# Value products of a cross-attention moved from the odd steps to the end of the even steps

### Which function is being tuned?

```python
q = (x @ Wq + bq).reshape(B, N, NUM_HEADS, HEAD_DIM)
k = (y @ Wk + bk).reshape(B, M, NUM_HEADS, HEAD_DIM)
v = (y @ Wv + bv).reshape(B, M, NUM_HEADS, HEAD_DIM)
scores = jnp.einsum('bnhd,bmhd->bhnm', q, k) * scale
attn = jax.nn.softmax(scores, axis=-1)
out = jnp.einsum('bhnm,bmhd->bnhd', attn, v).reshape(B, N, IMAGE_DIM)
h = jax.nn.relu(out @ W1 + b1)
return h @ W2 + b2
```

### What was edited?

The quad of value products is issued behind the third transpose group of the even steps (0, 2, 4, 6) instead of between the second scores and the second transpose group of the odd steps. The last quad of a batch thereby moves from step 1 of the next batch to its step 0, ahead of the transpose of the reciprocals, and the load of the next keys and values into that buffer waits for that transpose alone instead of for the spread of step 1.

```diff
             for b in range(2, B):
-                sp.wait_ge(otx_full, 2 * (b - 2) + 2)
+                sp.wait_ge(otx_full, 2 * (b - 2) + 1)
                 load_kv(b, b % 2)
...
             def xattn_tensor(b, prev, nxt, e):
                 for p in range(NP):
-                    owner, last_pair = (prev, NP - 1) if p == 0 else (b, p - 1)
+                    owner, last_pair, side = (prev, NP - 1, 1 - e) if p == 0 else (b, p - 1, e)
...
                     if b is not None:
                         scores(b, 2 * p + 1, e)
                     if owner is not None:
-                        if p == 1 and prev is not None:
-                            pe.wait_ge(otx_free, prev * 2 + 1)
-                            values_quad(prev, KD - 1, 1 - e)
-                        elif p % 2 and p > 1:
-                            if p == 3:
-                                wait(pe, ox_norm, b)
-                            values_quad(b, p // 2 - 1, e)
                         transpose_group(owner, last_pair, 1)
                         if p == 1 and prev is not None:
                             sums_spread(prev)
                             pe.wait_ge(otx_free, prev * 2 + 2)
                         transpose_group(owner, last_pair, 2)
-                    elif p == 1 and prev is not None:
-                        pe.wait_ge(otx_free, prev * 2 + 1)
-                        values_quad(prev, KD - 1, 1 - e)
+                        if p % 2 == 0:
+                            if p == 2:
+                                wait(pe, ox_norm, b)
+                            values_quad(owner, last_pair // 2, side)
```

### Where does the old version spend its time?

The page is one execution under the profiler, slowest core; times in us unless marked ns, Lnnn a source line. Parts: engine busy times, 40 slices in busy tenths (PEclk is TensorE's granted clock), DMA queues, the critical chain, the costliest instruction groups (busy, mean ns, idle before and its releaser), DMA issues.

```text
span 2241.0 us, 27121 instructions
## 1 busy us (share of the span) xinstructions
PE 2050.9 (92%) x9777; PEld 1339.3 (60%) x9777; DVE 1495.9 (67%) x2013; ACT 866.7 (39%) x1362; POOL 105.3 (5%) x166
## 2 busy tenths in 40 slices
PE   5999999989999888999999989898999999969986
PEld 2455455556665588777777854674666665534443
DVE  2899998777678436999999442643566661156674
ACT  2533333211211235888888411321555552111221
POOL 0000000011010003000000200000100000000000
PEclk9999999999999899999999999669999999979998
DMA  5556653632331307999999410004112110300000
GB/s 194 180 173 174 193 174 119 226 117 83 120 106 57 125 1 267 359 362 363 365 360 359 156 57 0 1 0 181 53 55 106 53 54 1 155 0 5 10 8 8
DMA packets 89051, 301.39 MB, mean 134 GB/s; under 512 B 11352, under 2 KB 30540, under 8 KB 70412
## 3 DMA queue, kind: packets, MB, share of 16 engines
q1 hardware_dynamic: 80620, 276.48, 34.5%
q0 software_dynamic: 8352, 23.87, 3.2%
HBM read 252.50 MB, written 47.81 MB: 134 GB/s over the span
## 4 chain that ended last, share of the span: by engine, by line
PE 73%; DVE 12%; issue 9%; ACT 4%; POOL 1%; DMA 1%; SPq 0%; DVEq 0%; ACTq 0%
PE PS L963 7%; PE PS L1069 6%; PE PS L836 6%; PE PS L745 5%; PE PS L756 4%; PE PS L859 3%; PE PS L975 3%; PE PS L1086 3%; DVE ARENA L1590 3%; PE PS L840 3%; DVE ARENA L1574 3%; PE PS L890 2%; PE PS L1041 2%; PE PS L1048 2%; PE PS L935 2%
## 5 line engine op out<-in xcount | busy, mean ns | idle before, releaser
L1760 DVE TENSOR_TENSOR SPLIT<-REST,SPLIT 128x1024 fp32r<-128x1024 f32 x244 | 295.1, 1224 | 31.8 <-ACT SPLIT L1220 20.8
L1220 ACT ACTIVATE SPLIT<-REST 128x1024 fp32r<-128x1024 f32 x244 | 256.3, 1060 | 59.9 <-PE PS L863 37.5
L963 PE MATMUL PS<-ARENA 128*100 128x361 f32 x512 | 182.5, 480 | 5.0 <-issue 4.7
L836 PE MATMUL PS<-SPLIT 128*128 128x512 f32 x640 | 172.3, 391 | 1.5 <-issue 1.5
L1348 ACT ACTIVATE SQ<-PS,ARENA 100x722 f32<-100x722 f32 x128 | 110.6, 864 | 145.3 <-DVE ARENA L1953 145.3
L1953 DVE TENSOR_REDUCE ARENA<-PS 100x1 f32<-100x722 f32 x128 | 116.4, 910 | 72.0 <-PE PS L963 71.5
L1069 PE MATMUL PS<-ARENA 128*128 128x512 f32 (+1 forms) x336 | 137.1, 569 | 0.7 <-ACT ARENA L1406 0.7
L836 PEld LDWEIGHTS PS<-SPLIT 128*128 128x128 f32 x640 | 120.9, 189 | 26.9 <-issue 1.8
L679 PE MATMUL PS<-ARENA 128*128 128x512 f32 (+1 forms) x288 | 128.5, 592 | 0.0
L745 PE MATMUL PS<-ARENA 128*100 128x361 f32 x384 | 122.9, 470 | 4.9 <-ACT ARENA L1181 4.9
L674 PE MATMUL PS<-ARENA 128*128 128x361 f32 x384 | 123.2, 466 | 0.0
(11 more groups left out here) (290 smaller groups left out, 3537.4 us busy)
## 6 DMA issues: line engine op xcount, KB each, us to landing
REST<-in_wcr SPq DMA_DIRECT2D x120, 1024.0 KB, 5.6
ARENA<-bc_rows SPq DMA_DIRECT2D x32, 800.0 KB, 5.7
ARENA<-in_ctxT SPq DMA_DIRECT2D x16, 1083.0 KB, 10.0
keys<-SQ SPq DMA_DIRECT2D x64, 180.5 KB, 5.9
ARENA<-keys SPq DMA_DIRECT2D x8, 1444.0 KB
ARENA<-values SPq DMA_DIRECT2D x8, 1280.0 KB
values<-SQ SPq DMA_DIRECT2D x35, 256.0 KB, 6.2
ARENA<-in_wf POOLq DMA_DIRECT2D x33, 256.0 KB, 3.3
```

Source lines behind the costliest of these rows:

```text
L836: pe.matmul(PS[:, 2 * fh + w, :], XBK[e][part][:, n, :], CHW[slot][:, w, :], start=(n == 0 and part == 0), stop=False)
L963: last = pe.matmul(PS[0:L, 2 * (h % 2) + half, 0:SH], QBX[e][:, h // 4, h % 4, :], KX[e][:, h // 4, half * SH:(half + 1) * SH], start=True ...
L1220: act.activation(CHW[c % 4].rearrange("p j o -> p (j o)"), CR[slot][:, c % 2 * CW:(c % 2 + 1) * CW], ACT.Copy).then_inc(ck_high, 1)
L1760: v.tensor_tensor(CLW[c % 4].rearrange("p j o -> p (j o)"), CR[slot][:, c % 2 * CW:(c % 2 + 1) * CW], CHW[c % 4].rearrange("p j o -> p (j ...
```

### How fast was the old version?

| | |
|---|---|
| time, median of 3 | 2244.99 us (2242.62 to 2248.17) |
| profiled execution, its own time | 2242.62 us |
| its span | 2241.0 us |
| mean granted TensorE clock | 0.956 |
| TensorE matmul busy | 2050.9 us (92%) |
| VectorE busy | 1495.9 us (67%) |
| ScalarE busy | 866.7 us (39%) |
| scores, L963 | 182.5 us, 512 matmuls, first at 1571.7 us, last at 1853.0 us |

### Did it help?

Change in run time: +3.0%.

The changed kernel takes 2312.39 us against 2246.45 us, medians of four runs each. The ratio is 1.0295, 95% interval 1.0277 to 1.0314: slower by 66 us. The forecast was 2302 us, range 2287 to 2318.

A forecast was written before the change was run, and what follows sets the result against it. The prediction took TensorE as the limit of the second cross-attention (34.33 of 35 us busy). To 2245 us it added 53 us for 31 waits and 4 us for 7 boundaries: 2302 us, range 2287 to 2318.

The forecast's parts named there:

- no work is added and the wait is the price: Second cross-attention: no arithmetic added or removed; TensorE idles 1.64 us, some 1.7 with release, at 31 places: 53 us.
- only move: Second cross-attention: the quad's 1.25 us (48 matmuls) go from odd step to preceding even step, without adding time.
- the next scores stand behind the quad although their banks are free: End of even steps: TensorE executes in order, so the next scores wait behind the quad; part of 1.7 us each.
- the other engines' slack does not give it back: Steps after a quad: nothing makes the 1.7 us up, as the other step is already 3.4 us of matmuls.
- the rival that the prediction named: Following steps run faster, as ScalarE and VectorE are caught up, returning 1.7 us; near 2245 us, within 0.3%: chance 0.02.
- The turn of a batch: At 7 batch boundaries the quad no longer covers ScalarE's turn before the row-sum copy: 0.6 us each, 4 us.
- The earlier load: Key and value loads issued earlier gain nothing, as no wait on them is in the way.
- The missed term: the clock: A lower TensorE clock, from more idle time, would lengthen the time further; no size given.

### Why was the prediction right, and which of its terms was missed?

**The cause of the 66 us.** Moving the quads behind the transposes that feed them makes TensorE wait for ScalarE's copy of the last of these transposes, 1.69 us (1.78 at seven of them) at each of 31 places between the first and the last scores. Two steps take 10.05 us instead of 8.27, so each place costs 1.78 us and all of them 31 x 1.78 = 55 us. The runs show this from three sides. With the inner quads (the three of a batch's own steps) put at the same spot in the step, but one step later, when their copies are old, the kernel took 2249.5 us, 1.0013 times the time before. With ScalarE's copy put ahead of the exponential that had delayed it, the idle fell to 0.87 us and the time from 2312.4 to 2289.4 us. With only the last quad of each batch moved it took 2259.6 us, 13 us more than before: 14.8 us for seven places, less one stretch of half clock.

**That no work is added and the wait is the price: right, to 0.1 us at a place.** The prediction took 1.64 us from the rows of before, as the distance from the end of the transposes to the end of the copy, and 1.7 us with the release. The trace has 1.69 us of idle, and two steps take 1.78 us longer; over the 31 places that is 55 us where the prediction had 53. The 1.25 us of the quad "only move", as predicted, at all places but one: the last inner quad stood behind the last scores and now stands ahead of them, 1.2 us. What made the reading possible: in the old order copy and exponential already ran at those times, hidden behind TensorE's next scores, and the move did not change their order on ScalarE.

**That the next scores stand behind the quad although their banks are free: right.** Both exponentials that free the banks were done when the quad started, and the scores began at 1684.36, behind it. The Trainium skill says in "TensorE: Matmul & The Clock Gate", section "Step-by-step: what each phase is for", that weight loads may be pulled ahead while matmuls stay in program order. The trace agrees for the matmuls: none of the scores' is issued in the 1.69 us before the quad. Their weight load is not pulled ahead of the waiting quad either; it starts at 1684.36 as well.

**That the other engines' slack does not give it back: right.** VectorE idles 3.62 us before the first maximum behind a quad, but the step that follows still takes 3.55 us, which TensorE's own work nearly fills; a step without a quad took 3.47 us before. So no step runs faster behind a quad, as the rival that the prediction named would have it.

**The turn of a batch: 0.6 us predicted, 0.4 us by the trace.** The prediction said that a quad taken out of step 1 no longer covers ScalarE's turn before the row-sum copy. The reason is right: before, ScalarE waited 0.83 us for the source of that copy, and now the copy starts 0.43 us after its source is ready, behind the exponential. TensorE's wait there grew from 0.67 to 1.05 us. A turn without a slow stretch was 12.39 us from quad to quad in the kernel with part of the idle filled, 10.21 us before: 2.18 us, of which 1.78 are the quad's and 0.40 this term, seven times 2.8 us. The prediction's 0.6 us was an estimate without a sum behind it.

**The earlier load: no effect, right.** With the load put back alone the kernel took 2316.0 us, and the stage the same 349.2 us. Its time is 3.6 us longer than the changed kernel's, but in the profiled execution all of the 5.8 us that the span is longer lies ahead of the stage.

**The missed term: the clock.** The prediction named a lower clock as something that would lengthen the time and gave it no price. The trace has eight stretches of about 3.4 us at 1.2 GHz in this stage against three before, each worth 1.68 us: 5 x 1.68 = 8.4 us. With it the account closes: 55.2 us for the quads' places, 2.8 for the turns, 8.4 for the clock and 1.2 for the last inner quad are 67.6 us of the stage's 67.9. Most of the 10 us between the forecast of 2302 us and the measured 2312.4 us is this term. Such a fall to half clock begins soon after TensorE has idled: before the change only in step 2 after a turn with 0.67 us of idle, and after it also, at two places, right behind a quad that waited 1.69 us. The Trainium skill says in "TensorE: Matmul & The Clock Gate", section "What's actually happening", that the gate halves the clock by how busy TensorE has been recently; more idle time and more falls together agree with that. But the count does not follow the idle time simply. With 1.0 of the 1.7 us filled by needless transposes six falls stayed and the time was the same, 2312.9 us; with ScalarE's copy ahead of the exponential, which leaves 0.87 us of idle, there were seven; with only the last quads moved, which adds 1.69 us of idle just before the turn, there were two falls, fewer than before the change. Each count is from one profiled execution. That the longer idle brings the five extra falls is therefore not shown, and what decides each fall stays open.

### What carries over to other kernels?

On an engine that executes in order, a consumer put right behind its producer waits for the whole way in between: here transposes on TensorE, then a copy that stands behind a maximum and an exponential on two other engines. Keep such a consumer a step behind, and price a move before making it: on the timeline take the end of the last instruction that feeds it, at its new place, minus the time at which the engine gets there, times the number of places. Where the wait cannot be avoided, look at what stands ahead of the releasing instruction on its own engine; reordering that alone gave back 23 of 66 us.

### What did the runs show of the hardware?

Idle gaps of 0.7 to 1.7 us, with TensorE busy around them, were followed at some places by about 3.4 us at half clock, and at most places by none. Each fall cost this chain 1.68 us. The changed kernel and the one with its load put back, one profiled execution each, had the same eight falls at the same places of the stage (the first 51.1 us behind the first scores in both). That speaks against chance, though two executions do not settle it. Neither more idle nor less idle moved their number in proportion: 31 gaps went with eight falls at 1.69 us, seven at 0.87 us and six at 0.66 us, and seven gaps of 1.69 us with two.
